# Queries and keys of the first attention stored once, split into two parts where they are used

## The chip, the cores and the metric

The kernel runs on one core of one Trainium2 chip. The metric is the device time in microseconds (us) of one execution, the median of several.

## The reference

Two layers over x of shape (4, 2048, 256), float32:

```python
xn = layernorm(x)
x = x + recurrence(xn) + routed_attention(xn)     # 16 heads, 4 chosen per sequence, head size 64
xn = layernorm(x)
x = x + causal_attention(xn) + channel_mix(xn)    # 16 heads, head size 16
```

The change touches the routed attention alone. For each of the 4 sequences a router picks 4 of 16 heads and gives each a gate g. For each picked head:

```python
Q, K, V = (xn @ Wq + bq) * g, (xn @ Wk + bk) * g, (xn @ Wv + bv) * g     # 2048 x 64 each
out = softmax(Q @ K.T / 8) @ V
```

## The kernel before

Seven stages run one after the other, with a barrier between: `recurrence`, `route`, `project0`, `attend0`, `between`, `attend1`, `close`. In each, every engine has its own program, and semaphores order them. `pipelined` runs a body once per block of 512 tokens; `at(d)` in it is the block d places after the current one, so that an engine can work for a later block. The middle blocks run in a hardware loop of eight bodies, the first and last ones are written out.

**The two-part products.** Queries and keys are multiplied in TensorE's rounded float32 (`F32R`). To keep the precision, a value a is split into a rounded part `hi` and the rest `lo` = a - hi, and a product is the sum hi*hi + hi*lo + lo*hi.

**project0** makes queries, keys and values of the picked heads, block by block (16 blocks, 4 per sequence `b`; `q` is the place in the sequence). Per block TensorE fills four banks `qk_ps[:, o]` (o = 0, 1 queries, o = 2, 3 keys; two heads of 64 rows each) and `v_ps`. For each o ScalarE writes `hi` with the bias added and rounded (L563), then VectorE writes `lo` = product + bias - `hi` (L592); VectorE writes the values `vs` (L595). TensorE fills bank o of the next block once `lo_ready` says it has been read. SyncE's queue does everything else in one order: per block two stores of `hi`, two of `lo` (L508) and one of `vs` (L510), each of queries and keys 512 KB; and in the blocks q = 1 and q = 2 first the staging of the next sequence's weights, two heads each time, six DMAs per head (L489, L493, L495). At q = 0 ScalarE waits for all staged weights and rounds them to `w_hi` (L552), VectorE makes `w_lo` (L575), and TensorE begins the sequence. `x_hi` and `x_lo` are made one block ahead.

**attend0** handles 8 units (two heads of one sequence) of 4 blocks of 512 queries each; `side` is the buffer of a unit. SyncE loads a unit's `q_hi, k_hi, q_lo, k_lo` and `v` (1 MB each, L703, L704), four blocks before its first block, once the unit before the previous one is done. TensorE's order in a block runs over sixteen x (128 keys each): `score(x)`, which for both heads w sums k_hi*q_hi, k_hi*q_lo, k_lo*q_hi and the row of subtracted maxima into a bank of `score_ps` (L750); two `chunk` products (L760) for the block two ahead, whose maxima VectorE takes (L884); and at x = 1, 5, 9, 13 the products of probabilities and values (`pv`, L773) of four earlier x. `score_ps` has 4 banks, that is two x: `score(x)` waits for the exponentials of x - 2. ScalarE makes the exponentials `probs` (L835), two per x, and copies the previous block's result to `u` (L841) at x = 1. The sums over keys are added up by VectorE (x = 3, 7, 11, 15; L898) and by GpSimd (all other x; L861, m counts them from 0 to 11, m = 1 adds the first two), in the order of x. A ring of 8 x holds `probs`.

```python
for n, (k_, q_) in enumerate(((k_hi, q_hi), (k_hi, q_lo), (k_lo, q_hi), (unit_row, minus))):
    for w in range(W):
```

`between` later has an operation of the kind that the change adds: GpSimd subtracts a rounded part from a value to give `xs_lo` (L1249).

Of the kernel before, what the change touches and what calls it, by code (L numbers as in the profile page):

```python
# [7 lines left out]
ALU = mybir.AluOpType  # L8
# [7 lines left out]
P = 128  # L16
# [422 lines left out]
def project0(nc, xnT, Wq, Wk, Wv, bq, bk, bv, chosen, qk_hi, qk_lo, v0, passed):  # L439
# [3 lines left out]
    hi_v, lo_v = (a.rearrange("r (b o u) d (q n) -> b q r (u d) o n", b=B, o=2, n=BLOCK) for a in (qk_hi, qk_lo))  # L443
    v0_v = v0.rearrange("b p (q s) e -> b q p s e", s=S)
    with ExitStack() as ctx:
# [9 lines left out]
        hi, lo = sb("hi", [P, 2, 4, BLOCK], F32R), sb("lo", [P, 2, 4, BLOCK], F32R)  # L455
# [7 lines left out]
        qk_ready, hi_ready, lo_ready = sem("qk_ready"), sem("hi_ready"), sem("lo_ready")  # L463
        v_ready, vs_ready, stored = sem("v_ready"), sem("vs_ready"), sem("stored", 2)
        STORES = 4 + 1
# [12 lines left out]
        def _(e):  # L478
# [19 lines left out]
            def body(at):  # L498
                cur = at(0)
                if cur is not None:  # L500
                    s = cur

                    if s.q in SPREAD and not (isinstance(s.b, int) and s.b == B - 1):
                        weights(s.b + 1, SPREAD[s.q])
                    for ready, tile, view in ((hi_ready, hi, hi_v), (lo_ready, lo, lo_v)):
                        e.wait_ge(ready, (s.t + 1) * 4)
                        for r in range(2):
                            e.dma_start(at_step(view, s.b)[s.q, r], tile[:, s.slot, 2 * r:2 * r + 2].bitcast(F32)).then_inc(stored[s.slot], 16)  # L508
                    e.wait_ge(vs_ready, s.t + 1)
                    e.dma_start(at_step(v0_v, s.b)[s.q], vs[:, s.slot]).then_inc(stored[s.slot], 16)  # L510
# [7 lines left out]
        def _(e):  # L518
            def body(at):
# [5 lines left out]
                for o in range(4):  # L525
                    if s.q == 0 and o % 2 == 0:
                        e.wait_ge(w_lo_ready, s.b * 3 + o // 2 + 1)
                    wait(e, lo_ready, (s.t - 1) * 4 + o + 1)
# [3 lines left out]
                    mm.then_inc(qk_ready, 1)  # L532
# [12 lines left out]
        def _(e):  # L545
            def body(at):
# [21 lines left out]
        def _(e):  # L568
            def body(at):
                nxt, cur = at(1), at(0)  # L570
                if cur is not None and cur.q == 0:
# [4 lines left out]
                    wait(e, hi_ready, cur.t * 4)  # L576
                    wait(e, lo_ready, cur.t * 4)
# [8 lines left out]
                if cur is not None:  # L586
# [14 lines left out]
def attend0(nc, qk_hi, qk_lo, v0, gates, o0, ident, passed):  # L601
# [11 lines left out]
    hi_v, lo_v = (a.rearrange("r (u w) d n -> u r (w d) n", w=W) for a in (qk_hi, qk_lo))  # L613
# [52 lines left out]
    with ExitStack() as ctx:  # L666
# [19 lines left out]
        unit_in = sem("unit_in", 2)  # L686
# [5 lines left out]
        LOADS = 5  # L692
# [3 lines left out]
        def _(e):  # L696
            def load(s):
# [3 lines left out]
                h, l = at_step(hi_v, s.b), at_step(lo_v, s.b)  # L701
                for dst, src in ((q_hi, h[0]), (k_hi, h[1]), (q_lo, l[0]), (k_lo, l[1])):
                    e.dma_start(dst[:, i].bitcast(F32), src).then_inc(unit_in[i], 16)  # L703
# [117 lines left out]
        def _(e):  # L821
            def body(at):
                cur, prev = at(0), at(-1)
                if cur is not None and cur.q == 0:
                    e.wait_ge(staged, (cur.b + 1) * 2)
                for x in range(KT):
                    if cur is not None:
# [15 lines left out]
            pipelined(e, n_blocks, 2 * QB, body, ahead=0, behind=1)  # L843

        @block.gpsimd
        def _(e):
            def body(at):
                s = at(0)
                if s is None:
                    return  # L850
                for m in range(1, len(by_pool)):
                    x = by_pool[m]
                    for w in range(W):
                        e.wait_ge(exp_done, s.t * N + x * W + w + 1)
                        if m == 1:
                            wait(e, summed, (s.t - 2) * W + w + 1)
                            a = probs[:, by_pool[0] % RING, w]
                        else:
                            e.wait_ge(added_p, s.t * NP + (m - 2) * W + w + 1)
                            a = sum_p[:, s.slot, w]  # L860
                        e.tensor_tensor(sum_p[:, s.slot, w], a, probs[:, x % RING, w], ALU.add).then_inc(added_p, 1)  # L861

            pipelined(e, n_blocks, 2 * QB, body, ahead=0, behind=1)
# [891 lines left out]
def program(nc, out, x, Wa, Wx, ba, bx, Lam, Wq0, bq0, Wk0, bk0, Wv0, bv0, Wr0, br0, Wo0, bo0,  # L1755
# [9 lines left out]
    qk_hi, qk_lo = dram("qk_hi", (2, B * K0, DH0, T)), dram("qk_lo", (2, B * K0, DH0, T))  # L1765
# [3 lines left out]
    with ExitStack() as ctx:  # L1769
# [6 lines left out]
        with nc.sbuf_tensor("program_xnT", [P, C, B * T], F32) as xnT:  # L1776
            recurrence(nc, x, Wa, Wx, ba, bx, Lam, xnT, yT, means, ident[:], passed)
            route(nc, means, Wr0, br0, chosen, gates)
            project0(nc, xnT, Wq0, Wk0, Wv0, bq0, bk0, bv0, chosen, qk_hi, qk_lo, v0, passed)
        attend0(nc, qk_hi, qk_lo, v0, gates, o0, ident[:], passed)  # L1780
# [19 lines left out]
```

## Time and profile before

| | |
|---|---|
| runs | 4147.28 us median of 3 (4140.88 to 4157.58) |
| profiled execution | 4155.63 us, span 4153.9 us, mean granted clock 0.916 |
| busy in the span | TensorE 3756.8 us (90%), VectorE 2937.8 (71%), ScalarE 2251.1 (54%), GpSimd 1437.3 (35%) |
| project0 | about 204 to 396 us |
| attend0 | about 396 to 1711 us |
| DMA | 314.65 MB moved, hardware queue 28.9% of 16 engines' span |

Times in the trace are microseconds from the start of the span. PE is TensorE, PEld its weight load, DVE VectorE, ACT ScalarE, POOL GpSimd, SPq the queue in which SyncE issues DMAs. L563 is line 563 of the kernel before. A matmul's duration in the trace is longer than its distance to the next, since matmuls overlap.

### The profile page before, as it was taken

How to read it: one execution, taken by the hardware profiler on the slowest of the kernel's cores; microseconds unless marked ns; L12 is line 12 of the kernel's file. 1: busy time of each engine (PE TensorE's matmuls, PEld its weight loads, DVE VectorE, ACT ScalarE, POOL GpSimd, SP SyncE). 2: the span in 40 equal slices, each digit the busy share in tenths (PEclk: the TensorE clock that was granted, in tenths of full speed). 3: DMA queues.
4: the chain of work that ended last, by engine and by line, in shares of the span. 5: the costliest groups of instructions: out<-in, count | busy, mean ns of one | idle time of the engine just before them, and what ended most of it. 6: DMA issues, size and time to landing. Idle time of an engine off the chain costs nothing. (4 is left out here: it accounts for less than half of the span.)

```text
span 4153.9 us, 78702 instructions
## 1 busy us (share of the span) xinstructions
PE 3756.8 (90%) x24496; PEld 2111.4 (51%) x24496; DVE 2937.8 (71%) x4030; ACT 2251.1 (54%) x4267; POOL 1437.3 (35%) x1842
## 2 busy tenths in 40 slices
PE   7666799999999999699993999999999999999998
PEld 3265355555555555488771444444444444444436
DVE  7744888878788886266665877777777777877731
ACT  6732345545455555334330766666666666766661
POOL 1100477777777777533320111111111111111110
PEclk9888799999999999799995999998899999989978
DMA  4358101101101100256554233333333333322207
GB/s 137 113 193 297 51 10 58 57 9 60 57 9 57 60 9 6 75 183 203 198 176 61 32 47 47 47 46 48 47 48 46 48 48 48 47 28 38 35 6 247
DMA packets 252831, 314.65 MB, mean 76 GB/s; under 512 B 65914, under 2 KB 193018, under 8 KB 240122
## 3 DMA queue, kind: packets, MB, share of 16 engines
q1 hardware_dynamic: 252410, 309.43, 28.9%
q8 instruction: 216, 3.54, 0.4%
q14 instruction: 205, 1.68, 0.2%
HBM read 166.11 MB, written 134.22 MB: 72 GB/s over the span
## 5 line engine op out<-in xcount | busy, mean ns | idle before, releaser
L1626 DVE TENSOR_REDUCE attend_part<-attend_item_ps 128x2 f32<-128x1024 f32 (+3 forms) x1280 | 1300.4, 1060 | 405.7 <-PE attend_item_ps L1498 270.7
L1575 ACT ACTIVATE attend_probs<-attend_score_ps 128x512 f32<-128x512 f32 (+3 forms) x2560 | 1179.2, 540 | 666.8 <-PE attend_score_ps L1526 663.9
L861 POOL TENSOR_TENSOR attend_sum_p<-attend_sum_p,attend_probs 128x512 f32<-128x512 f32 x640 | 886.3, 1412 | 231.8 <-ACT attend_probs L835 225.2
L835 ACT ACTIVATE attend_probs<-attend_score_ps,attend_scale_u 128x512 f32<-128x512 f32 x1024 | 625.1, 684 | 582.2 <-PE attend_score_ps L750 576.3
L1526 PE MATMUL attend_score_ps<-attend_qs,attend_ks 49*128 49x512 f32 (+3 forms) x2560 | 789.8, 469 | 68.8 <-DMA attend_qs<-attend_row 39.0
L1606 POOL TENSOR_SCALAR_AFFINE_SELECT attend_probs<-attend_probs 128x128 f32<-128x128 f32 x1024 | 290.5, 292 | 1591.4 <-ACT attend_probs L1575 1572.3
L884 DVE TENSOR_REDUCE attend_part<-attend_item_ps 128x1 f32<-128x512 f32 x1024 | 657.2, 685 | 122.7 <-PE attend_item_ps L760 117.8
L1498 PE MATMUL attend_item_ps<-attend_ks,attend_qs 48*128 48x512 f32 (+3 forms) x2560 | 621.3, 433 | 98.0 <-DMA attend_v<-v 54.6
L1526 PEld LDWEIGHTS attend_score_ps<-attend_qs,attend_ks 49*128 49x128 f32 x2560 | 346.9, 199 | 664.0 <-ACT attend_probs L1575 486.9
L1539 PE MATMUL attend_pv_ps<-attend_probs,attend_v 128*32 128x512 f32 (+3 forms) x5120 | 655.2, 586 | 3.2 <-ACT attend_probs L1575 2.3
L1498 PEld LDWEIGHTS attend_item_ps<-attend_ks,attend_qs 48*128 48x128 f32 x2560 | 371.2, 204 | 219.8 <-DVE attend_part L1626 122.6
L773 PE MATMUL attend_pv_ps<-attend_probs,attend_v 128*64 128x512 f32 x2048 | 468.2, 599 | 0.0
L760 PE MATMUL attend_item_ps<-attend_k_hi,attend_q_hi 64*128 64x512 f32 x1024 | 263.7, 480 | 55.9 <-DVE attend_part L884 28.7
L773 PEld LDWEIGHTS attend_pv_ps<-attend_probs,attend_v 128*64 128x64 f32 x2048 | 135.8, 137 | 252.4 <-issue 200.7
L750 PE MATMUL attend_score_ps<-attend_q_hi,attend_k_hi 64*128 64x512 f32 x1024 | 239.1, 445 | 6.7 <-issue 3.6
L750 PE MATMUL attend_score_ps<-attend_minus,attend_unit_row 64*128 64x512 f32 x1024 | 214.4, 401 | 0.0
L750 PE MATMUL attend_score_ps<-attend_q_hi,attend_k_lo 64*128 64x512 f32 x1024 | 213.5, 399 | 0.0
L750 PE MATMUL attend_score_ps<-attend_q_lo,attend_k_hi 64*128 64x512 f32 x1024 | 212.7, 398 | 0.0
L1504 PE MATMUL attend_item_ps<-program_later,program_pick 64*128 64x128 bf16 x2048 | 206.1, 233 | 0.0
L760 PEld LDWEIGHTS attend_item_ps<-attend_k_hi,attend_q_hi 64*128 64x128 f32 x1024 | 121.1, 195 | 165.4 <-DVE attend_part L884 125.6
L861 POOL TENSOR_TENSOR attend_sum_p<-attend_probs 128x512 f32<-128x512 f32 x64 | 80.8, 1284 | 324.7 <-ACT attend_probs L835 324.7
L1539 PEld LDWEIGHTS attend_pv_ps<-attend_probs,attend_v 128*32 128x32 f32 x5120 | 104.1, 111 | 156.1 <-ACT attend_probs L1575 88.2
(204 smaller groups left out, 4202.3 us busy)
## 6 DMA issues: line engine op xcount, KB each, us to landing
attend_v<-v SPq DMA_DIRECT2D x24, 1024.0 KB, 22.9
attend_qs<-parts SPq DMA_DIRECT2D x96, 256.0 KB, 8.9
attend_ks<-parts SPq DMA_DIRECT2D x96, 256.0 KB, 18.7
qk_hi<-project_hi SPq DMA_DIRECT2D x32, 512.0 KB, 4.2
qk_lo<-project_lo SPq DMA_DIRECT2D x32, 512.0 KB, 5.4
parts<-between_hi SPq DMA_DIRECT2D x32, 512.0 KB, 3.4
parts<-between_lo SPq DMA_DIRECT2D x32, 512.0 KB, 4.4
v<-between_vs SPq DMA_DIRECT2D x64, 256.0 KB, 3.0
```

The lines of the kernel that those rows point to most:

```text
L750: mm = e.matmul(score_ps[:, y % BANKS], lhs, rhs, start=(n == 0), stop=(n == 3))
L760: e.matmul(item_ps[:, slot], q_hi[rows, s.side, s.q * BLOCK + j * P:s.q * BLOCK + (j + 1) * P], k_hi[rows, s.side, kc * BLOCK:(kc + 1) * B ...
L773: mm = e.matmul(pv_ps[w * DH0:(w + 1) * DH0, :], v[:, s.side, x, w * DH0:(w + 1) * DH0], probs[:, x % RING, w], start=(x == 0), stop=(x == ...
L835: e.activation(probs[:, x % RING, w], score_ps[:, (x * W + w) % BANKS], ACT.Exp, scale=scale_u[:, s.side, w:w + 1]).then_inc(exp_done, 1)
L861: e.tensor_tensor(sum_p[:, s.slot, w], a, probs[:, x % RING, w], ALU.add).then_inc(added_p, 1)
L884: e.tensor_reduce(part[:, w, x // QB, x % QB:x % QB + 1], item_ps[:, slot], AX.X, ALU.max).then_inc(item_read, 1)
L1498: mm = e.matmul(bank[:, w, 0:width], qs[rows, s.slot, u_, tile:tile + P], ks[rows, s.slot, u_, kc * BLOCK:kc * BLOCK + width], start=True, ...
L1526: e.matmul(score_ps[:, x % BANKS, off:], ks[rows, s.slot, h // W, kt * P:(kt + 1) * P], qs[rows, s.slot, h // W, q * BLOCK + off:(q + 1) * ...
L1539: mm = e.matmul(pv_ps[h * HV:(h + 1) * HV, off:], v[:, s.slot, kt, h * HV:(h + 1) * HV], probs[:, (g * G1 + h) % RING, off:], start=(kt == ...
L1575: e.activation(probs[:, x % RING, off:], score_ps[:, x % BANKS, off:], ACT.Exp, scale=DH1 ** -0.5).then_inc(exp_done, 1)
L1606: e.affine_select(out=tile, in_=tile, compare_op=ALU.is_ge, fill=0.0, base=0, pattern=[[1, P]], channel_multiplier=-1).then_inc(masked, 1)
L1626: last = e.tensor_reduce(part[:, u_ * W:(u_ + 1) * W, j, kc], bank[:, :, 0:width], AX.X, ALU.max)
```

## The change

In `project0` one DRAM tensor `qk0` takes the place of `qk_hi` and `qk_lo`. Queries and keys are stored once, as float32 with the bias added. ScalarE drains the banks o = 0 and 2, VectorE o = 1 and 3. There are two stores of 512 KB per block in place of four; each waits for one bank of either engine.

In `attend0` a unit's loads are three: keys and queries, unrounded, into the tiles `k_lo` and `q_lo`, and `v`. ScalarE rounds them into `k_hi` and `q_hi`, eight pieces of 128x512, in the block three before the unit's first (`rounded`). GpSimd subtracts: `k_lo` = `k_lo` - `k_hi` in four pieces in the block two before, `q_lo` in four pieces in the block before the unit's first, each behind the adds of m = 2, 5, 8 and 11, that is x = 2, 6, 10 and 14 (`rest`). TensorE's first chunk of a unit waits for the eight roundings, and its first block's second group (n = 1) of x = 0 for the eight rests.

```diff
-        hi, lo = sb("hi", [P, 2, 4, BLOCK], F32R), sb("lo", [P, 2, 4, BLOCK], F32R)
+        qk = sb("qk", [P, 2, 4, BLOCK])
...
-        STORES = 4 + 1
+        STORES = 2 + 1
...
-                    for ready, tile, view in ((hi_ready, hi, hi_v), (lo_ready, lo, lo_v)):
-                        e.wait_ge(ready, (s.t + 1) * 4)
-                        for r in range(2):
-                            e.dma_start(at_step(view, s.b)[s.q, r], tile[:, s.slot, 2 * r:2 * r + 2].bitcast(F32)).then_inc(stored[s.slot], 16)
+                    for r in range(2):
+                        e.wait_ge(even_ready, s.t * 2 + r + 1)
+                        e.wait_ge(odd_ready, s.t * 2 + r + 1)
+                        e.dma_start(at_step(qk_v, s.b)[s.q, r], qk[:, s.slot, 2 * r:2 * r + 2]).then_inc(stored[s.slot], 16)
...
-                    wait(e, lo_ready, (s.t - 1) * 4 + o + 1)
+                    wait(e, (even_ready, odd_ready)[o % 2], (s.t - 1) * 2 + o // 2 + 1)
...
-                    for o in range(4):
-                        e.wait_ge(qk_ready, s.t * 4 + o + 1)
-                        e.activation(hi[:, s.slot, o], qk_ps[:, o], ACT.Identity, bias=bias[:, o:o + 1]).then_inc(hi_ready, 1)
+                    for o in (0, 2):
+                        e.wait_ge(product_ready, s.t * 4 + o + 1)
+                        e.activation(qk[:, s.slot, o], qk_ps[:, o], ACT.Identity, bias=bias[:, o:o + 1]).then_inc(even_ready, 1)
...
-                    for o in range(4):
-                        e.wait_ge(hi_ready, s.t * 4 + o + 1)
-                        e.scalar_tensor_tensor(out=lo[:, s.slot, o], in0=qk_ps[:, o], scalar=bias[:, o:o + 1],
-                                               in1=hi[:, s.slot, o].bitcast(F32), op0=ALU.add, op1=ALU.subtract).then_inc(lo_ready, 1)
+                    for o in (1, 3):
+                        e.wait_ge(product_ready, s.t * 4 + o + 1)
+                        e.tensor_scalar(qk[:, s.slot, o], qk_ps[:, o], bias[:, o:o + 1], None, ALU.add).then_inc(odd_ready, 1)
...
-        LOADS = 5
+        LOADS = 3
+        PIECES = 2 * QB
...
-                for dst, src in ((q_hi, h[0]), (k_hi, h[1]), (q_lo, l[0]), (k_lo, l[1])):
-                    e.dma_start(dst[:, i].bitcast(F32), src).then_inc(unit_in[i], 16)
+                for dst, r in ((k_lo, 1), (q_lo, 0)):
+                    e.dma_start(dst[:, i].bitcast(F32), at_step(qk_v, s.b)[r]).then_inc(unit_in[i], 16)
...
+                        if n == 1 and w == 0 and x == 0 and s.q == 0:
+                            e.wait_ge(rest, (s.b + 1) * PIECES)
...
-                if x == 0 and w == 0:
-                    e.wait_ge(unit_in[s.side], (s.uses + 1) * 16 * LOADS)
+                if x == 0 and w == 0 and s.q == 0:
+                    e.wait_ge(rounded, (s.b + 1) * PIECES)
...
-                cur, prev = at(0), at(-1)
+                ahead, cur, prev = at(3), at(0), at(-1)
...
                 for x in range(KT):
+                    if ahead is not None and ahead.q == 0 and x % 2 == 0:
+                        if x == 0:
+                            e.wait_ge(unit_in[ahead.side], (ahead.uses + 1) * 16 * LOADS)
+                        hi, raw = ((k_hi, k_lo), (q_hi, q_lo))[x // 2 // QB]
+                        cols = slice(x // 2 % QB * BLOCK, (x // 2 % QB + 1) * BLOCK)
+                        e.activation(hi[:, ahead.side, cols], raw[:, ahead.side, cols].bitcast(F32), ACT.Copy).then_inc(rounded, 1)
...
-            pipelined(e, n_blocks, 2 * QB, body, ahead=0, behind=1)
+            pipelined(e, n_blocks, 2 * QB, body, ahead=3, behind=1)
...
+                halves = [(d, at(d)) for d in (2, 1) if at(d) is not None and at(d).q == 0]
                 for m in range(1, len(by_pool)):
...
+                    for d, unit in halves if m % 3 == 2 else ():
+
+                        r, n = 2 - d, m // 3
+                        hi, raw = ((k_hi, k_lo), (q_hi, q_lo))[r]
+                        tile = raw[:, unit.side, n * BLOCK:(n + 1) * BLOCK]
+                        e.wait_ge(rounded, unit.b * PIECES + r * QB + n + 1)
+                        e.tensor_tensor(tile, tile.bitcast(F32), hi[:, unit.side, n * BLOCK:(n + 1) * BLOCK].bitcast(F32),
+                                        ALU.subtract).then_inc(rest, 1)
```

## Rows read from the trace of the kernel before

**Rows 1.** The page, its head.
```profile
span 4153.9 us, 78702 instructions
```

**Rows 2.** Windows: busy us of PE, PEld, DVE, ACT, POOL; granted clock, DMA share, GB/s.
```profile
1000.00:1500.00 500.00, 493.10 (x3107) 285.92 (x3105) 402.60 (x590) 257.13 (x421) 383.79 (x280) 0.99 0.12 39
1110.00:1112.00 2.00, 2.00 (x12) 1.57 (x12) 1.17 (x3) 1.26 (x2) 0.67 (x1) 0.50 0.33 98
1128.00:1130.00 2.00, 2.00 (x8) 0.73 (x8) 1.26 (x3) 1.26 (x3) 0.27 (x1) 0.50 0.00 0
```

**Rows 3.** Timeline, changes of sequence in project0: start, us, what ran, [idle before <-releaser].
```profile
264.59 1.67 ACT L552 ACTIVATE project_w_hi<-project_stage 128x512 fp32r<-128x512 f32 x3 [3.01 <-DMA project_stage_bias_v<-in_L_ffn_bv]
266.27 0.77 PE L473 MATMUL project_qk_ps<-project_x_hi,project_w_hi 128*128 128x512 f32 x1 [5.26 <-DVE project_w_lo L575]
...
310.34 0.79 PE L473 MATMUL project_qk_ps<-project_x_hi,project_w_hi 128*128 128x512 f32 x1 [8.35 <-DVE project_w_lo L575]
...
352.78 0.79 PE L473 MATMUL project_qk_ps<-project_x_hi,project_w_hi 128*128 128x512 f32 x1 [6.56 <-DVE project_w_lo L575]
```

**Rows 4.** Timeline of SyncE's queue in project0, and VectorE's values of block 4.
```profile
248.10 0.94 SPq L508 DMA_DIRECT2D qk_hi<-project_hi  x2
249.09 2.14 SPq L508 DMA_DIRECT2D qk_lo<-project_lo  x2
251.28 1.23 SPq L510 DMA_DIRECT2D v<-project_vs  x1
...
261.63 0.45 SPq L495 DMA_DIRECT2D project_stage_bias_v<-in_L_ffn_bv  x1
...
276.71 1.22 DVE L595 TENSOR_TENSOR project_vs<-project_v_ps,project_bias_v 128x1024 f32<-128x1024 f32 x1 [1.37 <-PE project_v_ps L475]
...
278.85 1.31 SPq L510 DMA_DIRECT2D v<-project_vs  x1
```

**Rows 5.** Timeline, end of project0 and start of attend0.
```profile
390.83 1.03 SPq L510 DMA_DIRECT2D v<-project_vs  x1
396.25 0.34 SPq L723 DMA_DIRECT2D attend_gate<-gates  x1
...
415.04 1.29 DVE L884 TENSOR_REDUCE attend_part<-attend_item_ps 128x1 f32<-128x512 f32 x2 [15.91 <-PE attend_item_ps L760]
```

**Rows 6.** Groups by line, project0: busy us, mean ns of one, idle before, releaser.
```profile
L552 ACT ACTIVATE project_w_hi<-project_stage 128x512 fp32r<-128x512 f32 x12 | 6.7, 619 | 34.7 <-DMA project_stage_bias_v<-in_L_ffn_bv 34.7
```

**Rows 7.** Timeline of ScalarE in attend0, one burst.
```profile
943.93 4.99 ACT L835 ACTIVATE attend_probs<-attend_score_ps,attend_scale_u 128x512 f32<-128x512 f32 x8 [3.88 <-PE attend_score_ps L750]
```

**Rows 8.** Timeline of GpSimd and TensorE at a unit's start (fourth unit).
```profile
917.45 8.42 POOL L861 TENSOR_TENSOR attend_sum_p<-attend_sum_p,attend_probs 128x512 f32<-128x512 f32 x6 [2.85 <-ACT attend_probs L835]
926.33 2.53 POOL L861 TENSOR_TENSOR attend_sum_p<-attend_sum_p,attend_probs 128x512 f32<-128x512 f32 x2 [0.46 <-ACT attend_probs L835]
...
927.12 0.40 PE L750 MATMUL attend_score_ps<-attend_q_lo,attend_k_hi 64*128 64x512 f32 x2
```

**Rows 9.** GpSimd's subtraction in between (by line); GpSimd and VectorE adding together (timeline).
```profile
L1249 POOL TENSOR_TENSOR between_xs_lo<-between_xs,between_xs_hi 128x512 fp32r<-128x512 f32 x32 | 37.3, 1186 | 63.8 <-ACT between_xs_hi L1216 63.8
...
961.59 1.75 DVE L898 TENSOR_TENSOR attend_sum_v<-attend_sum_v,attend_probs 128x512 f32<-128x512 f32 x1
962.75 1.74 POOL L861 TENSOR_TENSOR attend_sum_p<-attend_sum_p,attend_probs 128x512 f32<-128x512 f32 x1
```

**Rows 10.** Timeline: `u` of four blocks, and TensorE's weight load after a stall.
```profile
933.60 0.60 ACT L841 ACTIVATE attend_u<-attend_pv_ps 128x512 f32<-128x512 f32 x1 [3.16 <-PE attend_pv_ps L773]
972.19 0.60 ACT L841 ACTIVATE attend_u<-attend_pv_ps 128x512 f32<-128x512 f32 x1 [3.16 <-PE attend_pv_ps L773]
1088.61 0.60 ACT L841 ACTIVATE attend_u<-attend_pv_ps 128x512 f32<-128x512 f32 x1 [3.10 <-PE attend_pv_ps L773]
1133.49 0.60 ACT L841 ACTIVATE attend_u<-attend_pv_ps 128x512 f32<-128x512 f32 x1 [3.38 <-PE attend_pv_ps L773]
...
1125.62 0.19 PEld L750 LDWEIGHTS attend_score_ps<-attend_q_hi,attend_k_hi 64*128 64x128 f32 x2 [3.94 <-issue]
```

More of the change, by code:

```diff
@@ L436, in _, with project0 @@
             link(e.tensor_scalar(gate[:], ex[:], norm[:, 0:1], None, ALU.mult))
-def project0(nc, xnT, Wq, Wk, Wv, bq, bk, bv, chosen, qk_hi, qk_lo, v0, passed):
-    hi_v, lo_v = (a.rearrange("r (b o u) d (q n) -> b q r (u d) o n", b=B, o=2, n=BLOCK) for a in (qk_hi, qk_lo))
+def project0(nc, xnT, Wq, Wk, Wv, bq, bk, bv, chosen, qk0, v0, passed):
+    qk_v = qk0.rearrange("r (b o u) d (q n) -> b q r (u d) o n", b=B, o=2, n=BLOCK)
     v0_v = v0.rearrange("b p (q s) e -> b q p s e", s=S)
@@ L462, in project0 @@
         x_hi_ready, x_lo_ready = sem("x_hi_ready"), sem("x_lo_ready")
-        qk_ready, hi_ready, lo_ready = sem("qk_ready"), sem("hi_ready"), sem("lo_ready")
+        product_ready, even_ready, odd_ready = sem("product_ready"), sem("even_ready"), sem("odd_ready")
         v_ready, vs_ready, stored = sem("v_ready"), sem("vs_ready"), sem("stored", 2)
-        STORES = 4 + 1
+        STORES = 2 + 1
         LOADS = K0 * 6
@@ L531, in body @@
                         mm = product(e, qk_ps[:, o], w, [part[:, s.slot, c] for part in (x_hi, x_lo)], c)
-                    mm.then_inc(qk_ready, 1)
+                    mm.then_inc(product_ready, 1)
                 if s.q == 0:
@@ L575, in body @@
                         e.tensor_tensor(w_lo[:, n], stage[:, n], w_hi[:, n].bitcast(F32), ALU.subtract).then_inc(w_lo_ready, 1)
-                    wait(e, hi_ready, cur.t * 4)
-                    wait(e, lo_ready, cur.t * 4)
+                    wait(e, even_ready, cur.t * 2)
+                    wait(e, odd_ready, cur.t * 2)
                     e.tensor_copy(bias[:], stage_bias[:]).then_inc(bias_ready, 1)
@@ L598, in _, with attend0 @@
             pipelined(e, NBLK, 4, body)
-def attend0(nc, qk_hi, qk_lo, v0, gates, o0, ident, passed):
+def attend0(nc, qk0, v0, gates, o0, ident, passed):
     W = 2
@@ L612, in attend0 @@
     RING, BANKS, SLOTS = 8, 4, 3
-    hi_v, lo_v = (a.rearrange("r (u w) d n -> u r (w d) n", w=W) for a in (qk_hi, qk_lo))
+    qk_v = qk0.rearrange("r (u w) d n -> u r (w d) n", w=W)
     v0_v = v0.rearrange("b p t (k e) -> b k p t e", k=K0 // W)
@@ L685, in attend0 @@
         gates_in, consts, scaled, staged = sem("gates_in"), sem("consts"), sem("scaled"), sem("staged")
-        unit_in = sem("unit_in", 2)
+        unit_in, rounded, rest = sem("unit_in", 2), sem("rounded"), sem("rest")
         item_ready, item_read = sem("item_ready"), sem("item_read")
@@ L848, in body @@
                 s = at(0)
-                if s is None:
-                    return
+                halves = [(d, at(d)) for d in (2, 1) if at(d) is not None and at(d).q == 0]
                 for m in range(1, len(by_pool)):
[L852 to L863, printed above, removed]
+                    if s is not None:
+                        x = by_pool[m]
+                        for w in range(W):
+                            e.wait_ge(exp_done, s.t * N + x * W + w + 1)
+                            if m == 1:
+                                wait(e, summed, (s.t - 2) * W + w + 1)
+                                a = probs[:, by_pool[0] % RING, w]
+                            else:
+                                e.wait_ge(added_p, s.t * NP + (m - 2) * W + w + 1)
+                                a = sum_p[:, s.slot, w]
+                            e.tensor_tensor(sum_p[:, s.slot, w], a, probs[:, x % RING, w], ALU.add).then_inc(added_p, 1)
+                    for d, unit in halves if m % 3 == 2 else ():
[5 more added lines that the diff above has]
+                                        ALU.subtract).then_inc(rest, 1)
+            pipelined(e, n_blocks, 2 * QB, body, ahead=2, behind=1)
         @block.vector
@@ L1764, in program @@
     chosen, gates = dram("chosen", (B * K0,), U32), dram("gates", (B * K0,))
-    qk_hi, qk_lo = dram("qk_hi", (2, B * K0, DH0, T)), dram("qk_lo", (2, B * K0, DH0, T))
+    qk0 = dram("qk0", (2, B * K0, DH0, T))
     v0, o0 = dram("v0", (B, P, KT, K0 * DH0)), dram("o0", (B * T, K0 * DH0))
@@ L1778, in program @@
             route(nc, means, Wr0, br0, chosen, gates)
-            project0(nc, xnT, Wq0, Wk0, Wv0, bq0, bk0, bv0, chosen, qk_hi, qk_lo, v0, passed)
-        attend0(nc, qk_hi, qk_lo, v0, gates, o0, ident[:], passed)
+            project0(nc, xnT, Wq0, Wk0, Wv0, bq0, bk0, bv0, chosen, qk0, v0, passed)
+        attend0(nc, qk0, v0, gates, o0, ident[:], passed)
         between(nc, x, o0, yT, Wo0, bo0, Wq1, Wk1, Wv1, bq1, bk1, bv1, bo1, W_r, W_k, W_v, mu_r, mu_k,
```

1 line of the change is left out of this document (removed).

## The prediction

> **What bounds the kernel now.** I read the page first, then busy time by windows, then timelines of single engines in the two stages that the change touches: the projection (`project0`, about 204 to 396 us) and the first attention (`attend0`, 396 to 1711 us). The profiled span is 4153.9 us [rows 1]; that execution took 4155.63 us on the device, 1.73 us around the span.
>
> In the first attention TensorE is the bound: 493.10 of 500 us busy, while GpSimd has 383.79 and ScalarE 257.13 [rows 2]. So a microsecond for which TensorE waits there is a microsecond of the kernel, and work added to ScalarE or GpSimd is free only as long as TensorE doesn't wait for it. The reader is to look for a place where it does.
>
> In the projection TensorE works without a gap inside a sequence and stands still at the three changes of sequence: 5.26, 8.35 and 6.56 us [rows 3]. Ahead of each restart stands ScalarE's rounding of the new weights, which waited for the last staged weight DMA [rows 3]. That DMA is late because SyncE issues everything in one queue: two groups of weight DMAs, and between them the five stores of a block. In the first sequence those five take SyncE from 248.10 to 252.51 [rows 4]; they had long been ready. The last weight DMA goes out at 261.63 and ScalarE starts at 264.59 [rows 3, 4]. TensorE had ended at 266.27 - 5.26 = 261.0. So SyncE's issue time sets these three waits.
>
> **The change, part by part.**
>
> *Stores of the projection.* Four stores of queries and keys per block become two. The first two cost SyncE 0.94 us, the second two 2.14 us, and the one of the values 1.23 us, issued behind a full queue [rows 4]. With two stores left the block costs 0.94 + about 1.0: 0.94 + 2.14 + 1.23 + 0.1 of gaps - 1.94 = 2.4 to 2.5 us less, and a little (0.1 to 0.2) on the first weight DMA behind it. I take 2.6 us for the first change of sequence. At the second, the store of the values that stands ahead of the weight groups was also late: VectorE had the values at 276.71 + 1.22 = 277.93, the store went out at 278.85 and took 1.31 us [rows 4]. Those 0.92 us and 0.3 us of the issue go too: 3.8 us. The third is built like the second with less backlog; I take 3.2. Each stays under TensorE's wait there (5.26, 8.35, 6.56), so all of it counts: 9.6 us. Bounds: 2.2 each (only the two issues of the second pair), 6.6, and the whole of the three waits, 20.2.
>
> *Drain of the projection.* SyncE issues the last store at 390.83 and gets to the next stage's first DMA at 396.25 [rows 5]: 5.4 us, for a 0.5 MB store with 2 MB ahead of it. With 1 MB ahead I expect 2 us less (bounds 0 and 3).
>
> *ScalarE and VectorE in the projection.* Each does two drains of PSUM per block instead of four. TensorE doesn't wait for them inside a sequence: nothing.
>
> *Start of the attention.* Three loads of 1 MB instead of five, then eight roundings of 128x512 before the first score chunk. VectorE's first reduction came at 415.04 after 15.91 us without work [rows 5]; about 13 of them are the transfer of five tiles, 2.6 each, so two less give -5.2. The rounding is the same operation as that of the weights, 12 in 6.7 us, 0.56 each [rows 6]: 8 x 0.56 + 0.2 for the semaphore = +4.7. Sum -0.5. The eight subtractions follow on an idle GpSimd, under the chunks of two blocks: nothing. Bounds -2 and +2.
>
> *ScalarE in the attention.* Eight roundings in one block of every four. ScalarE runs the exponentials in bursts of eight and then waits for TensorE, as 3.88 us before the burst at 943.93 [rows 7]. A rounding stands ahead of every second pair of exponentials: the first of a burst lies in that wait, the second delays the later half of a burst by 0.56 us, and the scores that need the banks of those exponentials come only behind the value products, the stretch in which ScalarE waited those 3.88 us. So 0. If that cover were gone, 8 x 0.56 = 4.5 us per unit. The loads they wait for are issued a whole block (38.59 us [rows 10]) earlier.
>
> *GpSimd in the attention, and TensorE's new wait.* This is the heart of it. Eight subtractions per unit: four in the block two before it (keys), four in the block just before it (queries), behind the adds of x = 2, 6, 10 and 14. TensorE waits for all eight (`rest`) in the unit's first block, before the second group of matmuls of x = 0. The last subtraction stands behind the adds of x = 14, and TensorE is already at x = 0 when those adds begin: in the fourth unit's first block TensorE issues that matmul at 927.12, while GpSimd begins the adds of x = 14 only at 926.33 and takes 2.53 us [rows 8]. With the subtraction behind x = 10 in the run of six adds from 917.45 (8.42 us), and the same operation priced by its twin in the next stage, 1.19 us [rows 9]: 917.45 + 8.42 + 1.19 = 927.06; + 2.53 = 929.59; + 1.19 = 930.78. The subtractions behind x = 2 and 6 are swallowed by the 2.85 us in which GpSimd waited before 917.45. TensorE's wait is 930.78 - 927.12 = 3.66, with the signal 3.8 us. I find the same to 0.02 us at three of the other unit boundaries. Behind the waiting matmul stands TensorE's whole order: scores, chunks (VectorE), value products. The first unit is spared (its rests are made in the start), seven are not.
>
> GpSimd and VectorE disturb each other: an add of GpSimd beside VectorE's add took 1.74 us instead of 1.27, and VectorE's took 1.75 [rows 9]. One such meeting of a new subtraction makes the wait 4.3. The Trainium skill (SBUF — State Buffer, Who interferes with whom) says that VectorE with two SBUF inputs and GpSimd reading SBUF exclude one another; the trace agrees, 1.74 us. By this rule every subtraction can hold up an add of VectorE as well, which would make the sum 3 us larger if each of the seven waits met one; by the undisturbed rows it stays as it is.
>
> What a wait of that length costs, this trace shows once. At 1125.62 TensorE resumed after 3.94 us for which nothing is shown, at the same place of a block [rows 10]. From one `u` to the next that block took 1133.49 - 1088.61 = 44.88 us against 972.19 - 933.60 = 38.59 [rows 10]: 6.29 more. The granted clock was 0.50 at 1110 and again at 1128 [rows 2], the second right behind the wait. The first dip I put at 1.3 us (some 2.6 us at half pace), so the wait cost 6.29 - 1.3 = 5.0: itself and 1.05 for the clock behind it. Seven waits: 7 x (3.8 + 1.05) = 34 us. Bounds per wait: 3.6 and 5.4; 25 and 38.
>
> **The sum.** -9.6 - 2.0 - 0.5 + 34 = +21.9; the projection's waits get short enough that one clock dip behind them may vanish, -1. I take +21 us. Against the profiled execution 4155.6 + 21 = 4177; that execution is 8.3 us over the median of the runs, 4147.28, so the forecast in terms of it is **4168 us**. A measurement of this kernel can tell about 0.5% (21 us) from no change; the forecast lies on that edge.
>
> **Rivals.**
>
> *The wait is made up again.* TensorE doesn't lose what it waits, because ScalarE and VectorE get ahead meanwhile and the rest of the block runs tighter. For it: inside a burst the scores wait for banks that ScalarE has to free, and after a wait all banks are free. Against it: the block with 3.94 us of waiting made nothing up. Decides from the point where a wait costs less than 12.1 / 7 = 1.7 us. At 1 us each: 7 - 13 = -6, 4141 us, not slower. Chance 0.10.
>
> *The store issues don't set the weights' arrival*, only the drain and the start gain: -2.5 + 34 = +31, 4179 us. For it: the DMA queue itself is full in stretches. Against: the stores in question were ready long before they were issued. The Trainium skill (DMA: Bandwidth & Descriptors, Issuing engines are not separate DMA queues) calls a sequencer's time to start a DMA usually small relative to the DMA; the trace differs here, 2.14 us for two of them. Chance 0.12.
>
> *ScalarE's roundings come on the path*: 7 x 4.5 = 31 more, 4199 us. For it: ScalarE paces the scores inside a burst. Against: the waits between the bursts. Chance 0.06.
>
> *The forecast*, with waits between 3.6 and 5.4 us and the projection's gain between 8 and 16: 4155 to 4181. Chance 0.68. The remaining 0.04 is a shift of the 3.94 us stall at the loop's edge.
>
> **How the numbers follow.** The forecast's share lies half on either side of +21 us. Slower by over 0.5%: 0.68 x 0.50 + 0.11 + 0.06 = 0.50. Faster by over 0.5% needs most of the 20.2 us in the projection and waits that cost nothing: 0.05. Same: 0.45. The range reaches into both neighbours and takes the runs' own spread (4140.88 to 4157.58) in: 4150 to 4184.
>
> **What would show it.** In the trace after: the three waits of TensorE at the changes of sequence at about 2.7, 4.6 and 3.4 us; the attention's first reduction about 12 us earlier; seven waits of TensorE of 3.8 us for GpSimd at the third matmul pair of a unit's first block at the latest, none in between; from unit to unit 4.8 us more; subtractions of 1.2 us; ScalarE's roundings in its old waits. I'm wrong if the seven waits are missing or twice as long, if the blocks just before them grow (GpSimd holding up exponentials), or if the projection shrinks by less than 6 us or more than 16.

## The result, and the profile after

The changed kernel takes 4160.86 us, median of 14 runs (4147.83 to 4172.74), against 4145.24 us, median of 14 runs (4126.40 to 4157.58), for the kernel before. The ratio is 1.0037, 95% interval 1.0023 to 1.0051: slower by about 15 us. The page of the changed kernel's profile (the span, TensorE's busy time, the group of the second score product, the queue of the DMAs):

```profile
span 4161.3 us, 78686 instructions
...
PE 3761.7 (90%) x24496; PEld 2108.9 (51%) x24496; DVE 2940.5 (71%) x3998; ACT 2260.8 (54%) x4299; POOL 1516.7 (36%) x1906
...
L751 PE MATMUL attend_score_ps<-attend_q_lo,attend_k_hi 64*128 64x512 f32 x1024 | 215.6, 401 | 21.8 <-POOL attend_q_lo L875 21.8
...
q1 hardware_dynamic: 241402, 275.87, 26.6%
```

TensorE's work is unchanged, the bytes have fallen from 314.65 to 281.13 MB in all, and the second score product has a wait that it did not have: 21.8 us for GpSimd's subtraction (L875).

**The projection.** Timelines of ScalarE, TensorE and SyncE's queue in the changed kernel; the rows answer to [rows 3] and [rows 4]:

```profile
260.92 1.67 ACT L552 ACTIVATE project_w_hi<-project_stage 128x512 fp32r<-128x512 f32 x3 [3.62 <-PE project_v_ps L475]
...
262.94 0.76 PE L473 MATMUL project_qk_ps<-project_x_hi,project_w_hi 128*128 128x512 f32 x1 [2.12 <-DVE project_w_lo L575]
...
302.13 0.79 PE L473 MATMUL project_qk_ps<-project_x_hi,project_w_hi 128*128 128x512 f32 x1 [3.72 <-DVE project_w_lo L575]
...
341.16 0.66 PE L473 MATMUL project_qk_ps<-project_x_hi,project_w_hi 128*128 128x512 f32 x1 [2.72 <-DVE project_w_lo L575]
```

```profile
246.07 0.91 SPq L508 DMA_DIRECT2D qk<-project_qk  x2
247.03 0.88 SPq L510 DMA_DIRECT2D v<-project_vs  x1
...
257.81 0.45 SPq L495 DMA_DIRECT2D project_stage_bias_v<-in_L_ffn_bv  x1
```

The block's stores take SyncE 246.07 to 247.91, 1.8 us in place of 4.4; the last weight DMA goes out at 257.81, 3.8 us earlier, and now the weights are there before TensorE has done with the old ones: ScalarE's row of 260.92 belongs to a wait for `project_v_ps`, no longer for a DMA. TensorE's three waits are 2.12, 3.72 and 2.72 us, 8.56 in place of 20.17. The end and the start of the attention (SyncE's queue and VectorE), to be read beside [rows 5]:

```profile
378.01 0.34 SPq L510 DMA_DIRECT2D v<-project_vs  x1
381.48 0.34 SPq L722 DMA_DIRECT2D attend_gate<-gates  x1
...
399.25 1.29 DVE L899 TENSOR_REDUCE attend_part<-attend_item_ps 128x1 f32<-128x512 f32 x2 [14.88 <-PE attend_item_ps L761]
```

The next stage's first DMA goes out 14.8 us earlier than before, the first reduction 15.8 us earlier.

**A unit's first block.** GpSimd and TensorE at the start of the fourth unit, beside [rows 8]:

```profile
917.80 1.29 POOL L875 TENSOR_TENSOR attend_q_lo<-attend_q_lo,attend_q_hi 128x512 fp32r<-128x512 f32 x1
919.06 8.33 POOL L868 TENSOR_TENSOR attend_sum_p<-attend_sum_p,attend_probs 128x512 f32<-128x512 f32 x6
927.34 1.27 POOL L875 TENSOR_TENSOR attend_q_lo<-attend_q_lo,attend_q_hi 128x512 fp32r<-128x512 f32 x1
...
925.31 0.50 PE L751 MATMUL attend_score_ps<-attend_q_hi,attend_k_hi 64*128 64x512 f32 x2
928.66 0.80 PE L751 MATMUL attend_score_ps<-attend_q_lo,attend_k_hi 64*128 64x512 f32 x2 [2.85 <-POOL attend_q_lo L875]
```

GpSimd adds x = 12, 13 and 14 in one run to 927.39 and then subtracts to 928.61; TensorE does the first pair of x = 0 at 925.31 and the second not before 928.66. The chain of waits in the whole attention (line waited for: us, times, longest) has this seven times:

```profile
PE attend_score_ps L751 <- POOL attend_q_lo L875: 21.8, 7, 3.5
```

**The block before it.** The copy to `u` marks the blocks, as in [rows 10]. It stands at x = 1, so a stretch from one copy to the next holds x = 0 of the block in which it ends; it is called here after that block.

```profile
849.41 0.60 ACT L848 ACTIVATE attend_u<-attend_pv_ps 128x512 f32<-128x512 f32 x1 [3.11 <-PE attend_pv_ps L774]
892.87 0.60 ACT L848 ACTIVATE attend_u<-attend_pv_ps 128x512 f32<-128x512 f32 x1 [6.37 <-PE attend_pv_ps L774]
936.19 0.60 ACT L848 ACTIVATE attend_u<-attend_pv_ps 128x512 f32<-128x512 f32 x1 [2.67 <-PE attend_pv_ps L774]
```

The unit's first block (892.87 to 936.19) takes 43.32 us in place of 38.6. But so does the block before it, 43.46 in place of 39.54. At x = 0 of that block (VectorE, GpSimd, TensorE, timeline; then the windows behind two restarts of TensorE, in the projection and here, granted clock third from the end):

```profile
884.89 1.30 DVE L947 COPY attend_gate_u<-attend_gate 128x2 f32 x1
886.10 2.56 DVE L899 TENSOR_REDUCE attend_part<-attend_item_ps 128x1 f32<-128x512 f32 x4
...
884.90 1.26 POOL L875 TENSOR_TENSOR attend_k_lo<-attend_k_lo,attend_k_hi 128x512 fp32r<-128x512 f32 x1
...
886.84 0.60 PE L761 MATMUL attend_item_ps<-attend_k_hi,attend_q_hi 64*128 64x512 f32 x2 [1.53 <-DVE attend_part L899]
```

```profile
263.00:266.00 3.00, 3.00 (x7) 2.38 (x8) 2.29 (x5) 0.59 (x2) 0.00 (x0) 0.50 1.03 400
888.00:890.00 2.00, 2.00 (x8) 0.53 (x6) 0.66 (x2) 0.00 (x0) 0.61 (x1) 0.50 0.00 0
```

VectorE copies the gates of the next unit, 128x2 numbers, and is held for 1.30 us, for as long as GpSimd's subtraction of 884.90 runs; the reductions start behind it, TensorE waits 1.53 us for a bank, and works at the lower of its two clocks (1.2 GHz) at 888. At the same place the kernel before already had a wait, without a fall of the clock behind it:

```profile
890.65 0.60 PE L760 MATMUL attend_item_ps<-attend_k_hi,attend_q_hi 64*128 64x512 f32 x2 [0.95 <-DVE attend_part L884]
```

So the held copy added only some 0.6 us of waiting, and much of the 3.9 us by which this block grew is the clock's: it was 0.50 behind this wait, and 0.50 at 872 us too, before the copy was held. This copy takes 0.165 us in the median:

```profile
L947 DVE COPY attend_gate_u<-attend_gate x8: 155/165/1307, 424.3 to 1538.7; 128x2 f32<-128x2 f32 x4, 128x2 f32 x4
```

In this profile the copy of the gates was held three times. Twice (waits of 1.53 and 1.54 us) the clock fell behind it as well as earlier in the block, and the blocks took 43.46 and 43.37 us; once (1.62 us) it stayed at 1.00 in the whole block, which took 40.84. The copy of the scale ahead of it was held three other times, 1.19 to 1.21 us, with waits of 1.1 us and blocks of 39.3 us. A held copy alone isn't dear.

**ScalarE** did what was expected: in the block of the roundings they stand at the end of one burst and inside the next wait (timeline of ScalarE).

```profile
823.49 0.63 ACT L833 ACTIVATE attend_q_hi<-attend_q_lo 128x512 fp32r<-128x512 f32 x1
824.01 2.42 ACT L842 ACTIVATE attend_probs<-attend_score_ps,attend_scale_u 128x512 f32<-128x512 f32 x4
826.29 0.66 ACT L833 ACTIVATE attend_q_hi<-attend_q_lo 128x512 fp32r<-128x512 f32 x1
832.41 2.42 ACT L842 ACTIVATE attend_probs<-attend_score_ps,attend_scale_u 128x512 f32<-128x512 f32 x4 [5.46 <-PE attend_score_ps L751]
```

### The profile page after: what moved, and what is told of

It is laid out like the page before. It is cut to its first block and busy times, and to the rows that moved or that the text cites. A ratio compares the mean times of both kernels' runs of the same rounds, so it can differ in the third digit from the quotient of the medians.

```text
span 4161.3 us, 78686 instructions
## 1 busy us (share of the span) xinstructions
PE 3761.7 (90%) x24496; PEld 2108.9 (51%) x24496; DVE 2940.5 (71%) x3998; ACT 2260.8 (54%) x4299; POOL 1516.7 (36%) x1906
## 2 busy tenths in 40 slices
DMA packets 241829, 281.13 MB, mean 68 GB/s; under 512 B 65147, under 2 KB 192251, under 8 KB 231163
## 5 line engine op out<-in xcount | busy, mean ns | idle before, releaser
L751 PE MATMUL attend_score_ps<-attend_q_lo,attend_k_hi 64*128 64x512 f32 x1024 | 215.6, 401 | 21.8 <-POOL attend_q_lo L875 21.8
L751 PEld LDWEIGHTS attend_score_ps<-attend_q_hi,attend_k_hi 64*128 64x128 f32 x1024 | 99.1, 188 | 102.1 <-issue 62.6
```

The costliest lines, as they stand in the source:

```text
L751: mm = e.matmul(score_ps[:, y % BANKS], lhs, rhs, start=(n == 0), stop=(n == 3))
```

## The experiments

**e1: wait by piece.** In each block TensorE waits for the rests it reads.

```diff
-                        if n == 1 and w == 0 and x == 0 and s.q == 0:
-                            e.wait_ge(rest, (s.b + 1) * PIECES)
+                        if n == 1 and w == 0 and x == 0:
+                            e.wait_ge(rest, s.b * PIECES + QB + s.q + 1)
```

> The changed kernel with one number changed: in each block TensorE waits only for the rests that this block reads (the four of the keys and the one of its own queries), not for all eight in the unit's first block. All operations and their places stay. Theory (the wait for the last subtraction is the cost of the attention): the seven waits of about 3 us for GpSimd vanish, a unit's first block takes about 38.6 us again instead of 43.2, and the time falls by 7 x 4.6 = 32 us against the changed kernel, to about 16 us under the kernel before (ratio 0.996). Rival (GpSimd and ScalarE are simply loaded more, their lag or their disturbance of VectorE costs the time): the blocks stay near 43 us or the stall moves to another wait, ratio 1.003 as for the changed kernel.

Measured: 4131.58 us, ratio 0.9964 (0.9949 to 0.9979). The timeline of TensorE and GpSimd at the fourth unit, and the blocks:

```profile
914.67 0.40 PE L751 MATMUL attend_score_ps<-attend_q_lo,attend_k_hi 64*128 64x512 f32 x2
...
916.44 1.27 POOL L875 TENSOR_TENSOR attend_q_lo<-attend_q_lo,attend_q_hi 128x512 fp32r<-128x512 f32 x1
...
842.08 0.60 ACT L848 ACTIVATE attend_u<-attend_pv_ps 128x512 f32<-128x512 f32 x1 [3.16 <-PE attend_pv_ps L774]
881.88 0.60 ACT L848 ACTIVATE attend_u<-attend_pv_ps 128x512 f32<-128x512 f32 x1 [3.67 <-PE attend_pv_ps L774]
921.14 0.60 ACT L848 ACTIVATE attend_u<-attend_pv_ps 128x512 f32<-128x512 f32 x1 [3.15 <-PE attend_pv_ps L774]
```

TensorE takes the second product at 914.67 and is over three microseconds further when GpSimd ends the last subtraction at 917.71. Nothing but the threshold was edited, and that is worth 29 us against the first median of the changed kernel (4160.86 - 4131.58), 35 against e4, which ran along with it, and 38 us within the attention of one profile (1249.3 on average with the waits, 1211.4 without). The unit's first block is back to 39.26. Not all of the 38 us is the wait itself: the seven first blocks give 29, and 7 come from the blocks before them, since with the engines at other places only one copy of the gates was held.

**e2 and e3: each half alone.** e2 is the changed projection with the attention of before, and leaves out the rounding and the rests; e3 is the projection of before with the changed attention, and its rests come out as zero.

```diff
-    hi_v, lo_v = (a.rearrange("r (u w) d n -> u r (w d) n", w=W) for a in (qk_hi, qk_lo))
+    hi_v, lo_v = (a.rearrange("r (u w) d n -> u r (w d) n", w=W) for a in (qk0, qk0))
```

> The changed projection with its two stores per block, and the attention of before with five loads, all four of queries and keys read from the one stored tensor; left out are the rounding and the rests, so that the products aren't the reference's. Theory: the gain of the projection alone, TensorE's waits at the three changes of sequence 2.1, 3.7 and 2.7 us instead of 5.3, 8.4 and 6.6, and the earlier end: 13 to 15 us less than before, ratio 0.9965. Rival (the stores cost nothing that counts, the difference seen in the trace is chance): ratio 1.000.

```diff
-        attend0(nc, qk0, v0, gates, o0, ident[:], passed)
+        attend0(nc, qk_hi, v0, gates, o0, ident[:], passed)
```

> The projection of before with four stores, and the attention of the changed kernel, which loads the stored rounded parts as if they were the whole values; left out are the true rests (they come out as zero). Theory: the cost of the attention alone, seven first blocks of a unit 4.6 us longer and the start 0.5 to 1 us earlier: 30 to 33 us more than before, ratio 1.0075. Rival (the two parts disturb one another, or part of the wait is made up later): ratio 1.004 or less.

Measured: e2 4127.51 us, ratio 0.9958 (0.9942 to 0.9974), 17 us less (11 to 24). e3 4176.02 us, ratio 1.0069 (1.0048 to 1.0089), 29 us more (20 to 37). Together that is +11, and the whole change has +15 with +-6: within the intervals the halves add up, and no interplay is needed. e3's TensorE waits for GpSimd as the changed kernel's does:

```profile
PE attend_score_ps L752 <- POOL attend_q_lo L876: 21.2, 7, 3.4
```

**e4: the changed kernel once more.**

> The changed kernel once more, on the same chip as the three others, as their measure and for a second profile. Expected ratio to before 1.0037 as measured; the seven waits again at 3.0 to 3.7 us; and if the 16 us by which the stages behind the attention were shorter in its first profile came from the change, they are shorter again; if they were chance they are not.

Measured: 4166.51 us, ratio 1.0048 (1.0032 to 1.0063). The seven waits are there again, and so are three blocks of 43.4 to 43.6 us just before a unit.

**e6: weights issued by GpSimd**, everything else as before the change. They also go out as soon as the staging tile is free, no longer in the blocks q = 1 and q = 2.

```diff
         @block.sync
...
-            weights(0, range(K0))
             pipelined(e, NBLK, 4, body)
...
+        @block.gpsimd
+        def _(e):
+            e.dma_start(picks[:], chosen.rearrange("(o n) -> o n", o=1)).then_inc(picks_in, 16)
+            e.wait_ge(picks_in, 16)
...
+            for b in range(B):
+                weights(b, range(K0))
```

> The kernel before with four stores, but the weight DMAs of the projection are issued by GpSimd (idle there) as soon as the staging tile is free, so that SyncE's queue holds only stores. Theory (SyncE's issue time, not the volume of the stores, makes the weights late): TensorE's three waits at the changes of sequence fall from 5.3, 8.4 and 6.6 us to about 2.1 each, the kernel gains 13 to 18 us (ratio 0.996), as much as halving the stores gave. Rival (the DMA queues are full, the volume counts): the weights still arrive late behind the stores, the three waits shrink by less than 5 us in all, ratio 0.999 to 1.000.

Measured: 4135.62 us, ratio 0.9979 (0.9965 to 0.9993), 9 us less (3 to 15). TensorE's restarts, and ScalarE's first rounding of weights:

```profile
224.94 1.67 ACT L553 ACTIVATE project_w_hi<-project_stage 128x512 fp32r<-128x512 f32 x3 [21.43 <-DMA project_stage_bias_v<-in_L_ffn_bv]
...
264.94 0.47 PE L472 MATMUL project_qk_ps<-project_x_hi,project_w_hi 128*128 128x512 f32 x1 [2.12 <-DVE project_w_lo L576]
...
302.47 0.49 PE L472 MATMUL project_qk_ps<-project_x_hi,project_w_hi 128*128 128x512 f32 x1 [2.02 <-DVE project_w_lo L576]
...
340.03 0.49 PE L472 MATMUL project_qk_ps<-project_x_hi,project_w_hi 128*128 128x512 f32 x1 [2.02 <-DVE project_w_lo L576]
```

With all four stores and their volume in place, the waits fall to 2.12, 2.02 and 2.02 us, what the rounding of the weights itself takes. So the late weights were a matter of the order and time of issue in SyncE's queue, and the volume isn't what held them. Whether it was the other queue or the earlier time of issue, this edit does not separate. The first weights come 1.7 us later than before (ScalarE waited 21.43 us for them, before 19.76). The gain in the medians, 9 us, lies under the 13 to 18 that were expected; in the trace the first copy to `u` comes 13.6 us earlier than in the mean of before.

**e7: the copies on ScalarE**, on the changed kernel.

```diff
-                    e.tensor_copy(scale_u[:, mid.side], scale[:, bass.ds(mid.b * W, W)]).then_inc(staged, 1)
-                    e.tensor_copy(gate_u[:, mid.side], gate[:, bass.ds(mid.b * W, W)]).then_inc(staged, 1)
...
+                    e.activation(scale_u[:, mid.side], scale[:, bass.ds(mid.b * W, W)], ACT.Copy).then_inc(staged, 1)
+                    wait(e, factored, (mid.b - 1) * QB)
+                    e.activation(gate_u[:, mid.side], gate[:, bass.ds(mid.b * W, W)], ACT.Copy).then_inc(staged, 1)
```

> The changed kernel; the two tiny copies of scale and gate for the next unit are made by ScalarE instead of VectorE. In the changed kernel two or three of the blocks just before a unit took 43.4 us instead of 38.6, with VectorE's copy drawn out from 0.17 to 1.3 us beside GpSimd's new subtraction and the reductions, TensorE's chunk and its clock behind it. Theory (that meeting is the second cost of the change): these blocks take 38.6 to 39.6 us, 8 to 12 us less in all, ratio about 1.002. Rival (the blocks are long from something else, such as TensorE waiting out GpSimd's lag): they stay at 43.4, ratio 1.004.

Measured: 4142.77 us, ratio 1.0000 (0.9985 to 1.0016): 18 us less than the changed kernel's median (15 by the ratios), more than was expected. Timeline at the start of the block before the fourth unit, the blocks there, and the wait for the subtraction, which is untouched:

```profile
877.59 0.20 ACT L830 ACTIVATE attend_gate_u<-attend_gate 128x2 f32 x1
878.25 2.57 DVE L905 TENSOR_REDUCE attend_part<-attend_item_ps 128x1 f32<-128x512 f32 x4
878.53 1.30 POOL L881 TENSOR_TENSOR attend_k_lo<-attend_k_lo,attend_k_hi 128x512 fp32r<-128x512 f32 x1
...
843.06 0.60 ACT L854 ACTIVATE attend_u<-attend_pv_ps 128x512 f32<-128x512 f32 x1 [3.16 <-PE attend_pv_ps L774]
883.33 0.60 ACT L854 ACTIVATE attend_u<-attend_pv_ps 128x512 f32<-128x512 f32 x1 [3.08 <-PE attend_pv_ps L774]
926.59 0.60 ACT L854 ACTIVATE attend_u<-attend_pv_ps 128x512 f32<-128x512 f32 x1 [2.66 <-PE attend_pv_ps L774]
```

```profile
PE attend_score_ps L751 <- POOL attend_q_lo L881: 20.9, 7, 3.4
```

GpSimd's subtraction at 878.53 has VectorE's reductions beside it and no copy; they run at their 0.64 us each. The block before the unit takes 40.27 us in place of 43.46, the unit's first block still 43.26. The attention takes 1235.3 us, 14 less than the changed kernel's average, and 12.5 of them are in the seven blocks before a unit (275.1 in place of 287.6); the rest of the 18 us lies outside it, with nothing edited there.

**e8: all together**: e1, e6's issue by GpSimd on the changed projection, and e7.

> All together: the changed kernel, TensorE waits only for the rests it reads, the copies on ScalarE, the weight DMAs on GpSimd. Theory: 1.004 of the changed kernel less 32 us for the wait, less 3 to 8 for the copies (fewer of the long blocks were left with the wait by piece), less about 2 to 4 for the weights (TensorE's waits there were 2.1, 3.7 and 2.7 and can't fall under 2.1): ratio 0.994 to 0.995, the fastest of all. Rival: GpSimd's DMA issue is slower than SyncE's and nothing is gained over the wait by piece, 0.9964.

Measured: 4124.19 us, ratio 0.9945 (0.9924 to 0.9966), 23 us under the kernel before by the ratio and the fastest of all. TensorE's restarts have 2.12, 2.02 and 2.02 us of waiting, and no wait for a subtraction is left. The attention takes 1206.1 us, as in the kernel before (1206.7): with the waits by piece and the copies off VectorE, the roundings and subtractions cost nothing that shows. Its interval overlaps that of e1, so that the last step, from e1 to e8, is likely but not settled.

**e5, e9 to e12: more profiles.** In the first two profiles the stages behind the attention, in which nothing was edited, differed by 16 us.

> The kernel before once more, for a second profile. In its first profile the stages behind the first attention took 2442.8 us from the last copy of the attention to the end, in five profiles of edited kernels 2425 to 2429 us, though nothing in them was edited. If that was chance of one execution, it is about 2428 us here and the span about 4140; if the edits shorten the later stages, it is about 2443 us again.

> The kernel before, a third profile. The parts behind the attention's last copy took 2442.8 and 2431.8 us in its two profiles and 2426.9 and 2428.5 in the two of the changed kernel. If the change shortens them, all profiles of before stay over 2430 and all of the changed kernel under it; if it is chance, the two sets overlap, each spreading by some 15 us.

> The changed kernel, a third profile, for the same question: under 2430 us behind the attention if the change shortens the later stages, anywhere from 2415 to 2443 if not. In the attention the seven first blocks of a unit again at about 43.3 us, and two or three of the blocks before them at 43.4.

> The kernel before, a fourth profile, same question: over 2430 us behind the attention if the stages are longer there by anything but chance.

> The changed kernel, a fourth profile, same question: under 2430 us behind the attention if the change shortens the later stages.

Device times of these executions: before 4144.31, 4143.34 and 4157.39 us, changed 4154.77 and 4166.17 us. Cut at the first and last copy to `u`:

| us | start to the first `u` | attention | behind it | span |
|---|---|---|---|---|
| before | 504.6, 503.6, 503.3, 505.0 | 1206.5, 1207.1, 1206.5, 1206.7 | 2442.8, 2431.8, 2431.9, 2444.0 | 4153.9, 4142.6, 4141.6, 4155.7 |
| changed | 489.2, 487.7, 486.3, 488.2 | 1245.3, 1250.5, 1250.8, 1250.8 | 2426.9, 2428.6, 2415.7, 2425.3 | 4161.3, 4166.7, 4152.7, 4164.3 |
| means, difference | -16.3 | +42.6 | -13.5 | +12.8 |

The attention's +42.6 us is +31.0 in the seven first blocks of a unit (272.4 to 303.4, means of four), +12.5 in the seven blocks before them (275.1 to 287.6) and -0.9 in the rest.

e5 came out at 2431.8 us behind the attention, nearer to the 2428 that it called chance than to the 2443 of a real difference. All four of before lie over 2430 us, all four of the changed kernel under it: by what was written ahead of e9 to e12, the later stages are shorter with the change, though that line was drawn with four of the eight values known. Nearly all of it lies in `attend1`, between its first exponential and the first transpose of `close`: 1786.1, 1777.0, 1777.8 and 1787.6 us before, 1773.6, 1773.4, 1761.1 and 1770.2 us after. The other edited kernels have 1760 to 1774 there, also e6, which touches nothing but who issues the weights, and when. So it doesn't seem to hang on the change's own operations. Nor is it sure in size: e6's profile is of its fastest execution, 15 us under its median. TensorE stood at its lower clock for 343 to 368 us of `attend1` before and for 324 to 343 after, which goes the same way but doesn't explain it. What it hangs on I did not find, and it stays open.

## Why the prediction was right, and where it wasn't

The forecast was +21 us, measured is +15 (10 to 21); the direction, the size and the main cost, seven waits for the last subtraction, hold. One of its own signs of being wrong came true all the same: the blocks just before a unit grew. By its steps:

*Projection.* Forecast -9.6 for three waits and -1 for the clock. The waits fell by 11.6 us, to 2.12, 3.72 and 2.72 (I had 2.7, 4.6 and 3.4), and TensorE ends the stage at 376.7 in place of 389.5. e6 shows that the mechanism was the named one, SyncE's issue time. The rival that took the volume for the cause is refuted: by it only 2.5 us would have been gained, and e2 gains 17, of which 13.5 stand ahead of the first copy to `u` in its trace. The Trainium skill (DMA: Bandwidth & Descriptors, Issuing engines are not separate DMA queues) puts what several issuing engines save at the sequencer's time, usually small. In e6 it was not small for the waits: moving the issue to GpSimd takes 14 us out of TensorE's three, 20.17 to 6.16. The clock behind the first restart did not recover: after 2.12 us without a matmul it was 0.50 at 263 us.

*Drain and start.* Forecast -2 and -0.5; found 4.8 us in place of 6.7 from TensorE's end to the next stage, and -1.0 for loads and rounding. Right.

*ScalarE in the attention*: nothing, as forecast. The roundings take 0.63 us and lie where TensorE is the one awaited; e8, which has them all, spends no more in the attention than the kernel before.

*The wait for the last subtraction.* Forecast seven waits of 3.8 us, 4.85 each with the clock behind them, 34 in all. Found: seven, 21.8 us in all, 3.1 on average; the seven first blocks have 302.7 us together against 270.7 before, 4.6 each, 32 in all. The subtraction took 1.28 us, dearer than its twin's 1.19. The wait was still shorter, because the subtraction behind x = 10 did not push back the adds of x = 14, for which the forecast had charged 0.73 us (1.19 less a gap of 0.46). In e1, where nothing waits, those adds end at the fourth unit 4.70 us before the copy to `u` and TensorE's second product starts 6.47 before it; in the kernel before it is 4.74 and 6.48. What is left is 1.8 us of lag and the one subtraction: 3.04 us in e1. e1 takes the waits out and brings the first blocks back to 274.7 us. The rival that they would be made up is refuted.

*What I missed.* The forecast said that there would be no wait between, and I costed the meeting of GpSimd with VectorE by the adds of both alone. The copies of `scale_u` and `gate_u` stand at the start of a unit's last block, just when GpSimd makes the last subtraction of the next unit's keys, behind x = 14 of the block before. Held for one subtraction (1.30 us), VectorE passes part of it on to TensorE (a wait of 1.53 us in place of 0.95, and a clock of 0.50 behind). In the four changed profiles two or three of the seven blocks before a unit have 43.3 to 43.6 us, and the attention has grown by 42.6 us where I had 34; 12.5 of them are in these blocks, and the first blocks alone, 31.0, came out under the forecast. e7 removes the meeting and these 12.5 us with it. It is a case beside the one that I had cited from the Trainium skill (SBUF — State Buffer, Who interferes with whom): a copy of VectorE is among the instructions that it lists as able to take the pair of ports shared with GpSimd, under conditions. The trace agrees that the two exclude each other, 1.30 us in place of 0.165 for 128x2 numbers. I applied it to the large operations only.

*What saved the sum.* The 9 us that I missed in the attention are covered by 3 us more ahead of it (-16.3 where I had -13.1) and by 13.5 us less behind it, which nobody could have read from the profile before. That is luck: without the part behind the attention the sum of the profiles would be +26, and the figure came out nearer than its parts.

*Two sums.* From the bounds named for the forecast, waits of 5.4 us and a gain of 8 us in the projection, with the other terms as they were, I get about 4175 us for its upper end and not 4181; and the chance of slower by over 0.5% adds up to 0.51. Neither bears on the outcome, which at 0.4% was on the near side of that edge.

## What to carry to other kernels

A wait for all pieces of a batch, where the first reader needs one, costs as much as the last piece is late, and what the clock loses behind it: here seven times 4.6 us for pieces that were needed up to three blocks later. Before an operation is put on GpSimd, list what VectorE does at that moment, the tiny copies too, since here one of them was held as long as the whole operation. It was dear where TensorE's clock fell behind the wait. And where a queue issues both urgent loads and patient stores, count its issue time: moving the loads to an idle engine removed the same waits as halving the stores.

## What the runs showed of the hardware

- A copy of 128x2 float32 on VectorE took 1.30 us beside a subtraction of GpSimd of 1.26 us, and 0.165 us in the median.
- TensorE's granted clock was 0.50 behind a wait of 2.12 us in the projection and behind one of 1.53 us at the start of a block; behind one of 1.62 us at 1379 us, at the same place of another unit, it stayed at 1.00.
- Two stores of 512 KB cost SyncE 0.94 us, and 2.14 us right behind two others. In the last sequence of the changed kernel a pair took up to 3.17 us, which can include the second one's wait for its data. That a full queue is the reason for the 2.14 us was inferred, not shown.
- Two kernels with the same instructions in a late stage (`attend1`) differed there by 12 us in the means of four profiles each, 1782.1 and 1769.6 us.
